# The tail of the attention stage: another order on VectorE, weight rests moved to POOL, two normalized stacks by ScalarE

### What does this kernel compute?

```python
h = _L0_tok_ref(x, ...)                                    # (64, 5, 256)
h = h + _L0_attn_ref(_layernorm(h), w_qkv, w_out, ...)     # 32 heads of 32; the output is normalized again
h = h + _L0_ffn_ref(_layernorm(h), Wg, W1, W2)

def _L0_ffn_ref(x, Wg, W1, W2):
    probs = softmax(x @ Wg); top_w, top_i = top_k(probs, 2)
    combine = one_hot(top_i) * top_w / (sum(top_w) + 1e-08)
    h = square(relu(einsum('td,edh->teh', x, W1)))         # 8 experts, 256 -> 512
    y = einsum('teh,ehd->ted', h, W2)                      # 512 -> 256
    return einsum('te,ted->td', combine, y)
```

### What was edited?

VectorE takes the cut of the attended values ahead of the scores' maximum in units 9 to 11 and does no weight rests inside the units; (1, 0) and (2, 0) go to POOL. The pieces are spread anew: (3, 1), (2, 2), (1, 3) and (2, 3) are left for later; VectorE makes (3, 1) and (2, 2) after the gate and (2, 3) after `spread_in`, POOL makes (1, 3) after `root_split`. In the tail VectorE's steps are reordered, POOL works out minus mean times root, and ScalarE makes xn of stacks 0 and 1 with it. On PE two output products are swapped against others, the matmuls that only keep it warm are fewer, and the gate's products run the high part of x first and wait for its rest after.

```diff
-TAIL_WARM = (2, 4, 2, 2)
+TAIL_WARM = (3, 2, 1)
-                  9: [("out", 2), ("out", 6)], 10: [("out", 5), ("out", 7)], 11: [("out", 8)]}
+                  9: [("out", 2), ("out", 6)], 10: [("out", 5), ("out", 8)], 11: [("out", 7)]}
-        split_after[7], split_after[8], split_after[9] = [(1, 0), (1, 1)], [(2, 0), (2, 1), (3, 0)], [(1, 2), (1, 3), (3, 1)]
-        split_after[10], split_after[11] = [(2, 2), (2, 3)], [(3, 2), (3, 3)]
+        split_after[7], split_after[8], split_after[9] = [(1, 0), (1, 1)], [(2, 0), (2, 1)], [(3, 0), (1, 2)]
+        split_after[10], split_after[11] = [(3, 1), (2, 2)], [(1, 3), (2, 3), (3, 2), (3, 3)]
-        by_dve = [(1, 0), (2, 0), (3, 1), (2, 2), (2, 3), (5, 0)]
+        by_dve = [(3, 1), (2, 2), (2, 3), (5, 0)]
...
@@ PE: tail
-            pv(UNITS - 1)
-            out_project(UNITS - 2)
+            out_project(UNITS - 2)
+            pv(UNITS - 1)
+            keep_warm(TAIL_WARM[0], ACC_BANK[0])
+            out_project(UNITS - 1)
             add_residual(0)
-            out_project(UNITS - 1)
             add_residual(1)
             turn(1, 0, TURN_BANK[0])
...
-            gate(0)
-            up(0, range(0, 1), 0, TILE)
+            gate_high(0)
+            add_residual(2)
+            gate_rest(0)
+            turn(1, 1, TURN_BANK[1])
             keep_warm(TAIL_WARM[2], UP_BANK[2])
-            turn(1, 1, TURN_BANK[1])
-            add_residual(2)
-            keep_warm(TAIL_WARM[3], UP_BANK[2])
             pe.wait_ge(out_read, STACKS)
             turn(1, 2, TURN_BANK[2])
-            split_ready(STACKS + 2)
-            gate(1)
-            split_ready(STACKS + 3)
-            gate(2)
+            gate_high(1)
+            up(0, range(0, 1), 0, TILE)
+            gate_rest(1)
+            gate_high(2)
+            gate_rest(2)
             up(0, range(0, 1), TILE, REAL)
@@ ScalarE
+                if u == UNITS - 1:
+                    attended(u)
                 for j, piece in split_after[u]:
                     split(j, piece)
-            attended(UNITS - 1)
+            def normalized(s):
+                act.wait_ge(shift_ready, s + 1)
+                act.activation(xn[:, s, :], h[:, s, :], ACT.Identity, bias=shifted[:, s:s + 1], scale=rstd[:, 3, s:s + 1])\
+                   .then_inc(xn_act, 1)
             for s in range(STACKS):
+                if s < STACKS - 1:
+                    normalized(s)
                 turned(1, s, TURN_BANK[s])
@@ POOL
+            def shift_by_mean(s):
+                pool.wait_ge(mv_ready[3], s + 1)
+                pool.tensor_scalar(var[:, 0, s:s + 1], mv[:, 2, s, 0:1], -1.0, 0.0, ALU.mult, ALU.add).then_inc(mean_turned, 1)
+                ln_root(3, s)
+                pool.wait_ge(mean_turned, s + 1)
+                pool.wait_ge(root[3], s + 1)
+                pool.tensor_tensor(shifted[:, s:s + 1], var[:, 0, s:s + 1], rstd[:, 3, s:s + 1], ALU.mult).then_inc(shift_ready, 1)
             ln_root(2, 0)
             ln_root(2, 1)
-            ln_root(3, 0)
-            ln_root(3, 1)
+            shift_by_mean(0)
             ln_root(2, 2)
+            shift_by_mean(1)
             ln_root(3, 2)
...
             pool.wait_ge(root_split, 2)
-            for j, piece in (it for some in (split_after[11], *late_first.values()) for it in some):
+            for j, piece in (it for some in (*(split_after[u] for u in (10, 11)), *late_first.values()) for it in some):
                 if for_pool(j, piece):
                     split(j, piece)
@@ VectorE
             for u in range(UNITS):
+                if u >= 9:
+                    attended(u - 2)
                 top(u)
                 shift(u)
                 if u >= 1:
                     turn_probs(u - 1)
-                if u >= 2:
+                if 2 <= u < 9:
                     attended(u - 2)
-                if u == UNITS - 1:
-                    out_stats(0)
                 sums(u)
                 inverse(u)
                 k_copy(fill_a[u])
-                for j, piece in split_after[u - 1] if 8 <= u <= 10 else []:
-                    if not for_pool(j, piece):
-                        split(j, piece)
-            out_mean(0)
+                if u == UNITS - 2:
+                    out_stats(0)
+                    out_mean(0)
             centred(0)
+            attended(UNITS - 2)
             turn_probs(UNITS - 1)
-            attended(UNITS - 2)
...
-            for j, piece in split_after[10]:
-                split(j, piece)
+            for j, piece in (*split_after[10], *split_after[11]):
+                if (j, piece) in by_dve[:2]:
+                    split(j, piece)
             dve.wait_ge(root_turned, 1)
             dve.tensor_copy(spread_in[0:2 * EXPERTS, 0:REAL], ps[0:2 * EXPERTS, SHARE_BANK[1], 0:REAL]).then_inc(spread_ready, 1)
-            for some in late_first.values():
-                for j, piece in some:
-                    if not for_pool(j, piece):
-                        split(j, piece)
+            for j, piece in by_dve[2:]:
+                split(j, piece)
```

More of the change, by code:

```diff
@@ L185, in build @@
         rstd = sb("rstd", [P, 4, STACKS])
+        shifted = sb("shifted", [P, STACKS])
         stats = sb("stats", [P, STACKS, 6])
@@ L234, in build @@
         gate_split, zeros_ready = sem("gate_split"), sem("zeros_ready")
+        mean_turned, shift_ready, xn_act = sem("mean_turned"), sem("shift_ready"), sem("xn_act")
         rope_part, rope_y = sem("rope_part"), sem("rope_y")
@@ L540, in turn @@
             def turn(n, s, bank):
-                pe.wait_ge(xn_ready, STACKS * n + s + 1)
+                if n == 1 and s < STACKS - 1:
+                    pe.wait_ge(xn_act, s + 1)
+                else:
+                    pe.wait_ge(xn_ready, s + 1 if n == 0 else STACKS + 1)
                 for k in range(KC):
@@ L664, in _ @@
                 fill(fill_b[u])
-            keep_warm(TAIL_WARM[0], ACC_BANK[0])
             def add_residual(s):
@@ L691, in _ @@
             keep_warm(TAIL_WARM[1], SHARE_BANK[0])
-            split_ready(STACKS + 1)
             def up(e, some=range(HK), first=0, end=REAL):
@@ L711, in up, with gate_pairs, gate_high, gate_rest @@
                         mm.then_inc(up_mm, 1)
-            def gate(s):
+            def gate_pairs(s):
                 a = slice(TILE * s, TILE * (s + 1))
-                product(pe, ps[0:TILE, SHARE_BANK[0], EXPERTS * s:EXPERTS * (s + 1)],
-                        [((xT_hi[:, k, a], xT_lo[:, k, a]), (gate_hi[:, k, :], gate_lo[:, k, :]))
-                         for k in range(KC)]).then_inc(gate_mm, 1)
+                return (ps[0:TILE, SHARE_BANK[0], EXPERTS * s:EXPERTS * (s + 1)],
+                        [((xT_hi[:, k, a], xT_lo[:, k, a]), (gate_hi[:, k, :], gate_lo[:, k, :])) for k in range(KC)])
+            def gate_high(s):
+                pe.wait_ge(xT_high, STACKS + s + 1)
+                product_high(pe, *gate_pairs(s))
+            def gate_rest(s):
+                pe.wait_ge(xT_low, STACKS + s + 1)
+                product_rest(pe, *gate_pairs(s)).then_inc(gate_mm, 1)
             def turn_roots():
@@ L1305, in _ @@
                 k_copy(fill_a[u])
-                for j, piece in split_after[u - 1] if 8 <= u <= 10 else []:
-                    if not for_pool(j, piece):
-                        split(j, piece)
-            out_mean(0)
+                if u == UNITS - 2:
+                    out_stats(0)
+                    out_mean(0)
             centred(0)
+            attended(UNITS - 2)
             turn_probs(UNITS - 1)
-            attended(UNITS - 2)
             out_stats(1)
             out_mean(1)
+            centred(1)
             residual(0)
+            attended(UNITS - 1)
             residual_moments(0)
-            centred(1)
-            attended(UNITS - 1)
             residual(1)
-            residual_moments(1)
-            normalize(3, 0)
             out_stats(2)
@@ L1324, in _ @@
             centred(2)
-            turned(1, 0, TURN_BANK[0])
+            residual_moments(1)
             residual(2)
             residual_moments(2)
-            normalize(3, 1)
+            turned(1, 0, TURN_BANK[0])
             normalize(3, 2)
```

### What did one profiled run look like?

The page is one execution under the profiler, slowest core; times in us unless marked ns, Lnnn a source line. Parts: engine busy times, 40 slices in busy tenths (PEclk is TensorE's granted clock), DMA queues, the critical chain, the costliest instruction groups (busy, mean ns, idle before and its releaser), DMA issues.

```text
span 157.2 us, 4441 instructions
## 1 busy us (share of the span) xinstructions
PE 147.4 (94%) x1701; PEld 124.0 (79%) x1704; DVE 104.4 (66%) x258; ACT 88.9 (57%) x210; POOL 76.4 (49%) x104
## 2 busy tenths in 40 slices
PE   7999998999999999999789999969999999999991
PEld 2478773787777888788577799948989999999980
DVE  2937978769566776678988557587766757466401
ACT  3484357345666764767540146567879769284411
POOL 8900003599699612237985229900489782341000
PEclk9999999999999999999999999999999999999999
DMA  5899916994000080000027000950034000000002
GB/s 152 275 407 355 374 75 178 374 370 147 8 0 4 4 250 21 4 4 4 4 23 250 0 4 11 322 201 0 2 143 128 0 2 4 0 0 0 4 0 83
DMA packets 10902, 16.47 MB, mean 105 GB/s; under 512 B 705, under 2 KB 6658, under 8 KB 10882
## 3 DMA queue, kind: packets, MB, share of 16 engines
q1 hardware_dynamic: 10592, 16.00, 30.0%
q10 hardware_dynamic: 290, 0.18, 0.4%
HBM read 15.86 MB, written 0.33 MB: 103 GB/s over the span
## 4 chain that ended last, share of the span: by engine, by line
PE 67%; ACT 9%; DVE 9%; POOL 7%; issue 5%; DVEq 0%; ACTq 0%
PE ps L384 9%; PE ps L385 7%; PE ps L386 7%; PE ps L754 4%; PE ps L751 4%; PE ps L752 4%; PE ps L518 4%; PE ps L471 4%; PE ps L618 3%; POOL exp_lo L1054 3%; PE ps L599 3%; ACT hid_hi L950 3%; PE ps L527 2%; POOL prob L1046 2%; PE ps L392 2%
## 5 line engine op out<-in xcount | busy, mean ns | idle before, releaser
L1054 POOL TENSOR_TENSOR exp_lo<-raw,exp_hi 128x512 fp32r<-128x512 f32 x26 | 34.2, 1341 | 20.6 <-ACT exp_hi L911 19.8
L950 ACT ACTIVATE hid_hi<-relu 128x320 fp32r<-128x320 f32 x32 | 14.9, 465 | 13.9 <-DVE relu L1386 10.5
L751 PE MATMUL ps<-hid_hi,exp_hi 128*128 128x320 f32 x64 | 20.3, 317 | 1.4 <-DVE hid_lo L1395 0.9
L384 PE MATMUL ps<-xT_hi,exp_hi 128*128 128x320 f32 (+2 forms) x66 | 20.7, 314 | 0.2
L385 PE MATMUL ps<-xT_lo,exp_hi 128*128 128x320 f32 (+2 forms) x66 | 20.3, 307 | 0.0
L386 PE MATMUL ps<-xT_hi,exp_lo 128*128 128x320 f32 (+2 forms) x66 | 20.2, 307 | 0.0
L754 PE MATMUL ps<-hid_hi,exp_lo 128*128 128x320 f32 x64 | 19.8, 309 | 0.0
L752 PE MATMUL ps<-hid_lo,exp_hi 128*128 128x320 f32 x64 | 19.8, 309 | 0.0
L911 ACT ACTIVATE exp_hi<-raw 128x512 fp32r<-128x512 f32 x32 | 19.0, 620 | 0.0
L1395 DVE TENSOR_TENSOR hid_lo<-ps,hid_hi 128x320 fp32r<-128x320 f32 x24 | 11.8, 492 | 7.8 <-ACT ps L951 7.6
L1046 POOL TENSOR_TENSOR prob<-prob,ssum 128x240 f32<-128x240 f32 x12 | 8.2, 684 | 14.8 <-DVE ssum L1244 14.8
(11 more groups left out here) (181 smaller groups left out, 361.4 us busy)
## 6 DMA issues: line engine op xcount, KB each, us to landing
raw<-in_W SPq DMA_DIRECT2D x16, 512.0 KB, 6.8
qkv_raw<-in_w_qkv SPq DMA_DIRECT2D x6, 512.0 KB, 10.9
w_s<-in_w SPq DMA_DIRECT2D x3, 640.0 KB, 7.6
raw<-in_w_out SPq DMA_DIRECT2D x1, 1024.0 KB
rows_s<-in_rows SPq DMA_DIRECT2D x1, 384.0 KB, 10.8
xw_s<-in_xw SPq DMA_DIRECT2D x1, 256.0 KB, 2.6
xw_s<-in_xw SPq DMA_DIRECT2D x1, 224.0 KB, 3.5
consts_s<-in_consts SPq DMA_DIRECT2D x1, 170.0 KB, 10.7
```

Source lines behind the costliest of these rows:

```text
L384: pe.matmul(dst, w_hi, x_hi, start=(start and i == 0), stop=False)
L751: pe.matmul(dst, w_hi, x_hi, start=False, stop=False)
L950: act.activation(hid_hi[:, n % (2 * HK), :], relu[:, n % (2 * HK), :], ACT.Square).then_inc(hid_high, 1)
L1054: pool.tensor_tensor(exp_lo[:, slot, a], raw[:, j % RAW_SLOTS, a], exp_hi[:, slot, a].bitcast(F32), ALU.subtract).then_inc(raw_low_pool, 1)
```

### How fast was the old version?

| what | value |
|---|---|
| three timed runs | 159.09, 162.07, 162.07 us |
| the profiled execution: its time, its span | 159.03 us, 157.2 us |
| PE busy in the span | 147.4 us (94%) |
| VectorE, ScalarE, POOL busy | 104.4, 88.9, 76.4 us |
| 72.0 to 80.0 us (last units): PE, DVE, POOL busy | 7.10, 6.89, 7.30 of 8.00 us |
| 84.6 to 90.9 us (end of the tail): PE, DVE busy | 5.76, 3.72 of 6.30 us |
| 100 to 116 us (first experts): PE, DVE, ACT busy | 14.38, 12.23, 11.47 of 16.00 us |
| 116 to 151 us (the other experts): PE busy | 35.00 of 35.00 us |
| granted TensorE clock in each of these | 1.00 |

### What was expected?

The prediction took chains between engines as the bound where the change acts, with PE busy without a gap from about 116 us. The first down product about 2.1 us later gave 159.0 + 2.1 = 161.1 us, range 158.7 to 164.0 us.

### Did it help?

The kernel now needs 1.7% more time.

| what | before | changed |
|---|---|---|
| timed runs, us | 159.09, 162.07, 162.07, 158.39 | 162.38, 161.68, 164.29, 161.23 |
| median | 160.58 | 162.03 |
| mean granted clock of TensorE in the runs | 1.00 in the profiled one | 0.975, 0.965, 0.979, 0.989 |
| profiled execution: time, span | 159.03, 157.2 | 162.38, 160.5 |

The changed kernel is slower: ratio 1.0171, 95% interval 1.0134 to 1.0207. Both kernels also have executions that take some 2 to 3 us more (two such of the later kernels, traced, began their work 2.2 and 2.5 us later), and the ratios compare the others.

The account below looks back on a forecast made before the run.

Parts of the forecast that it names:

- the late load: Expert 5's load, behind POOL's rest of (1, 3): issued near 95.8 instead of 80.65 us, second half landing near 101.1 us.
- a gain of 0.4 us at the gate: In the tail: the gate's end 0.4 us earlier, included in the issue time of expert 5's load.
- ScalarE waiting for the load: Before the first down product: ScalarE wants expert 5's load at 98.9 us, its second half lands near 101.1 us.
- The risk that was named: On PE: a gap of over 2 us might cost the full clock for a while; that would pass 163 us.
- the products on POOL: Last units: probability products take 1.03 us beside a VectorE rest, 0.61 alone; two fall together, saving about 0.8 us.
- the 2.1 us: At the first down product: it comes about 2.1 us later than before, added to 159.0 us.

### Why was the prediction right in part, and where it failed?

**The outcome and its main cause.** The change made the kernel slower by 1.7% (1.3 to 2.1%). Two causes are shown, and they hide each other. The change took matmuls on zeros out of the tail, and TensorE then ran at half clock from about 91 to 97.8 us, so that the up products ended late. And it left the last rest of expert 1 to POOL behind the roots, so that expert 5's load went out at 97.3 instead of 80.65 us. The first down product came 3.2 us later, and the span grew by 3.3 us. With the load early again and ten such matmuls instead of three after the last output product, the ratio was 0.9997 (0.9945 to 1.0049). The load early again without these matmuls left a ratio of 1.0126 (0.9991 to 1.0260), three more matmuls with the load left late 1.0117 (1.0000 to 1.0234). In the kernel before, the late load alone cost a ratio of 1.0148 (1.0053 to 1.0244), and fewer warm matmuls alone 1.0289 (1.0206 to 1.0373), a part of which is a stop of TensorE that the edit doesn't explain. A third part of the 3.2 us is explained by neither: TensorE stood still twice in the last units, 1.0 us in all, with nothing in the profile to release it, ahead of the gate and so of both paths. The repaired kernel's trace has 0.19 us of such stops, so its ratio doesn't show that the two causes alone are the whole loss.

**The late load: mechanism right.** The prediction said that the load would wait for piece (1, 3), go out near 95.8 us, land near 101.1 us and move the first down product by 2.1 us, a gain of 0.4 us at the gate included. It went out at 97.3 us and landed at 102.87 us, the second half 5.14 us after its issue. Where three warm matmuls were put back and the clock held through the up products, the first down product moved by 1.3 us, and the gate was 1.1 us earlier. So the size was near as well: 0.7 us more at the gate make 1.4 us of the 2.1. With the late load alone in the kernel before, PE stood still for 3.07 us.

**But its place in the sum was wrong.** The prediction had ScalarE waiting for the load for over 2 us. It waited 0.32 us, since the up products, slowed by the clock, kept it busy until then. The load was only just the later of two delays. Where three warm matmuls were put back and the clock held in the up products, the wait was 3.12 us.

**The step that failed: the clock.** The prediction took 1.00 over from the kernel before and named a loss of the clock only as a risk behind a gap of over 2 us on PE. The clock fell at 91 us, some 12 us ahead of that place. PE had no gap of over 0.7 us there; from 84.6 to 90.9 us it was busy for 5.33 of 6.30 us, against 5.76 before. What had changed was what PE did before: three 512-column matmuls on zeros after the last output product, where the kernel before had eight. The prediction doesn't mention them, and so put them at nothing. The kernel before with the same three lost clock in all four runs (0.968 to 0.979), though one of the two falls that were traced began ahead of the missing matmuls; 16 of 20 runs of the kernel before kept 1.00. The firmer evidence is the changed kernel with the load early: with six such matmuls all four runs lost clock (0.974 to 0.989), with ten seven runs in ten kept it. The risk that was named is real as well: with three warm matmuls put back and the load late, the clock was 0.54 for 3.5 us behind 3.07 us of waiting. That fall is an event apart from the one at 91 us.

**The last units and the gate.** The prediction gave 0.8 us for the products on POOL that no longer run beside a rest on VectorE. They did fall to 0.6 us. But the trace of the kernel before has three that were slowed, 0.93, 0.93 and 1.03 us, and not two, so that the sum is 1.1 us. (The Trainium skill, "GPSIMD Engine Reference", section "1. Specifications", says that this engine shares its SBUF interfaces with VectorE and contends with VectorE's instructions of two SBUF inputs; the traces agree.) The gate was forecast 0.4 us earlier and came 1.0 us later, 92.28 against 91.31 us. Of that, two stops of PE in the last units take 1.0 us, and the half clock during the last gate products about half a microsecond. With clock and load repaired it came at 90.22 us, 0.7 us earlier than before once the earlier start of that execution is taken off; with only three matmuls put back it came at 90.13 us, 1.1 us earlier. So the gain of the order was underrated.

**What the new order brings in the end.** Nothing that was measured. In the trace of the repaired kernel the gain was spent again: POOL's sixth rest ran beside VectorE's first rests of the hidden values, which took 1.45 and 1.17 instead of 0.47 us. That cost was not in the prediction.

**The number and its base.** The measured median, 162.03 us, lies within the predicted range of 158.7 to 164.0 us and near the 161.1 us. That nearness is in part luck: 161.1 us was 159.0 + 2.1, built on the profiled execution of the kernel before, which is a ratio of 1.013, while the median of its three runs at hand was 162.07 us. Against that median the text forecast a small gain, though its argument was for a loss, and the kernel lost 1.7%. So this step failed too. And the 2.1 us stood for the load alone, while the 3.2 us that were measured hold the lost clock and the stops of TensorE. A forecast of a difference has to name the base it is added to, and to be given as a ratio where the runs of before lie 3 us apart.

**What stays open.** What the stops of PE without a releaser in the last units are (0.46 and 0.53 us in the changed kernel, up to 1.16 us elsewhere, none in the kernel before), whether an edit brings or removes them, and whether they help the clock to fall. Against that stands the kernel before with the late load alone: 1.4 us of such stops and all eight warm matmuls, and the clock stayed at 1.00 past 91 us. No trace shows the fall at 91 us in an execution without a stop. How the loss splits is known from single executions only. The late load with the clock held moved the first down product by 1.3 us, and the lost clock with the load early by about 1.8 us (0.5 of it a stop).

### What carries over to other kernels?

Matmuls that only keep TensorE warm are a part of the schedule: whoever takes some out compares the granted clock and the number of matmuls in equal windows, not the busy share. When work on a buffer is put off, look for the load that waits for that buffer; a transfer with 13 us of slack hides its dependence until the slack is gone. And where two delays overlap, a repair of one wins less than that delay costs alone: here neither single repair could be told from the full loss by its interval, and only the kernel with both repaired came back to 1.00.

### What did the runs show of the hardware?

- PE's busy share does not foretell the clock. With 6.00 of 6.30 us busy it fell 1.5 us later; with 5.76 us it stayed. The Trainium skill, "TensorE: Matmul & The Clock Gate", section "What's actually happening", describes a watch on the engine's activity that runs freely and isn't reset when a kernel starts, so that the same kernel meets it differently from run to run. The runs vary in that way, though none shows that this is the reason: with ten warm matmuls three runs in ten were at 0.984 to 0.989, and four in 20 of the kernel before were below 1.00.
- A lost clock need not show in the total: with ten warm matmuls the run at a mean clock of 0.989 took 158.75 us, one at 1.00 took 159.15 us.
- A 128x320 subtraction on VectorE took 1.45 us beside a rest on POOL and 0.47 us without it.
